# A graph layer with its columns in chunks of 8, 16, 16 and 24 tiles in place of eight chunks of 8

**Profile.** The page is one execution under the profiler, slowest core; times in us unless marked ns, Lnnn a source line. Parts: engine busy times, 40 slices in busy tenths (PEclk is TensorE's granted clock), DMA queues, the critical chain, the costliest instruction groups (busy, mean ns, idle before and its releaser), DMA issues.

```text
span 951.6 us, 12731 instructions
## 1 busy us (share of the span) xinstructions
PE 916.0 (96%) x4066; PEld 748.0 (79%) x4066; DVE 909.0 (96%) x1396; ACT 708.5 (74%) x1159; POOL 257.7 (27%) x167
## 2 busy tenths in 40 slices
PE   6999999999999999999999999999999999999991
PEld 5778888888888888888888888888888888777660
DVE  4799999999999999999999999999999999989994
ACT  6787777777777777777777777777777777677764
POOL 4754435232322322232132223213222222000000
PEclk9999999999999999999999999999999999999995
DMA  8079898888888887988888888888878889999941
GB/s 343 23 281 325 297 323 311 325 300 320 312 307 306 316 309 293 318 315 306 303 310 312 297 320 314 306 304 306 310 293 320 309 311 336 414 412 352 376 163 66
DMA packets 46930, 287.11 MB, mean 302 GB/s; under 512 B 5360, under 2 KB 5392, under 8 KB 14096
## 3 DMA queue, kind: packets, MB, share of 16 engines
q1 hardware_dynamic: 44560, 282.11, 80.9%
q10 hardware_dynamic: 2304, 4.20, 1.2%
HBM read 282.09 MB, written 4.19 MB: 301 GB/s over the span
## 4 chain that ended last, share of the span: by engine, by line
PE 87%; DVE 4%; issue 3%; ACT 2%; POOL 2%; DMA 1%; SPq 0%; DVEq 0%; ACTq 0%; POOLq 0%
PE bank L590 23%; PE bank L591 23%; PE bank L595 23%; PE bank L561 5%; PE bank L562 5%; PE bank L563 5%; ACT o_sb L338 2%; DVE lo_ring L393 2%; POOL scaled L232 1%; PE bank L537 1%; DVE stats L472 1%; PE bank L605 1%; POOL folded_sum L237 1%; DMA scaled<-W 1%; ACT scaled L290 0%
## 5 line engine op out<-in xcount | busy, mean ns | idle before, releaser
L322 ACT CAST hi_ring<-a_ring 128x1024 fp32r<-128x1024 f32 x512 | 535.8, 1058 | 193.8 <-PE bank L595 193.7
L393 DVE TENSOR_TENSOR lo_ring<-a_ring,hi_ring 128x1024 fp32r<-128x1024 f32 x512 | 639.0, 1283 | 1.6 <-ACT hi_ring L322 1.5
L590 PE MATMUL bank<-hi_ring,mix_lo 128*128 128x512 f32 x1024 | 402.4, 393 | 0.2 <-POOL mix_lo L244 0.2
L591 PE MATMUL bank<-hi_ring,mix_hi 128*128 128x512 f32 x1024 | 398.9, 390 | 0.0
L595 PE MATMUL bank<-lo_ring,mix_hi 128*128 128x512 f32 x1024 | 316.3, 390 | 4.7 <-DVE lo_ring L393 4.6
L232 POOL TENSOR_TENSOR scaled<-scaled 128x512 f32<-128x512 f32 x64 | 105.2, 1644 | 523.5 <-ACT scaled L290 310.3
L595 PEld LDWEIGHTS bank<-lo_ring,mix_hi 128*128 128x128 f32 x1024 | 191.5, 188 | 48.1 <-DVE lo_ring L393 8.2
L590 PEld LDWEIGHTS bank<-hi_ring,mix_lo 128*128 128x128 f32 x1024 | 192.3, 188 | 40.5 <-POOL mix_lo L244 0.7
L591 PEld LDWEIGHTS bank<-hi_ring,mix_hi 128*128 128x128 f32 x1024 | 192.3, 188 | 39.6 <-issue 0.5
L290 ACT ACTIVATE scaled<-bank,node 128x128 f32<-128x128 f32 x512 | 145.3, 368 | 8.9 <-PE bank L563 7.5
L412 DVE SCALAR_TENSOR_TENSOR part<-bank,node,part 128x128 f32<-128x128 f32 x384 | 108.7, 335 | 0.6 <-PE bank L563 0.6
(11 more groups left out here) (33 smaller groups left out, 218.4 us busy)
## 6 DMA issues: line engine op xcount, KB each, us to landing
a_ring<-adj SPq DMA_DIRECT2D x256, 1024.0 KB, 4.8
xT<-x_cols SPq DMA_DIRECT2D x16, 256.0 KB, 5.0
x_last<-x_cols SPq DMA_DIRECT2D x16, 256.0 KB, 9.0
x_blk<-x_rows SPq DMA_DIRECT2D x16, 256.0 KB, 7.4
out<-o_sb ACTq DMA_DIRECT2D x16, 256.0 KB, 3.9
scaled<-W SPq DMA_DIRECT2D x4, 256.0 KB, 4.6
w_sb<-W SPq DMA_DIRECT2D x1, 8.0 KB, 2.4
w1T_sb<-W1T SPq DMA_DIRECT2D x1, 8.0 KB, 5.3
```

What stands on the lines that cost most here:

```text
L322: nc.scalar.copy(hi_ring[:, g % RING], a_ring[:, i % AR, 2 * (pr % 2):2 * (pr % 2) + 2]).then_inc(hi_done, 1)
L393: nc.vector.tensor_tensor(lo_ring[:, g % RING], a_ring[:, i % AR, 2 * (pr % 2):2 * (pr % 2) + 2], hi_ring[:, g % RING], ALU.subtract).then ...
L590: nc.tensor.matmul(sums, mix_lo[:, c % 2, t], hi_ring[:, s, n], start=(t == 0), stop=False)
L591: nc.tensor.matmul(sums, mix_hi[:, c % 2, t], hi_ring[:, s, n], start=False, stop=False)
```

**Timings so far.**

- median of 3 runs: 954.8 us (953.26 to 954.87)
- profiled execution: 953.59 us, span 951.6 us
- PE busy (matmuls): 916.0 us, 96%
- VectorE (DVE) busy: 909.0 us, 96%
- ScalarE (ACT) busy: 708.5 us, 74%
- GpSimd (POOL) busy: 257.7 us, 27%
- low part of a pair (L393, DVE), 512 times: mean 1283 ns
- scaled sum into the mix (L412, DVE), 512 times: mean 335 to 337 ns
- drain of a unit (L447, DVE), 96 times: mean 677 ns
- folding sums (L232, L237, POOL), 64 times each: mean 1644 and 1482 ns
- PE waiting for the low part of a pair (L595 for L393): 4.6 us in all
- ACT waiting for PE to free the ring (L322 for L595): 193.7 us in all
- DMA, mean over the span: 302 GB/s

**Task.**

```python
# x (8192, 128), adj (8192, 8192), W1 (128, 16), W2 (16, 128, 128), b (16, 128), all float32
node = x @ W1
hw = jnp.einsum('nc,kcf->nkf', x, W2)
mix = jnp.einsum('nk,nkf->nf', node, hw)
y = x + jax.nn.relu(adj @ mix + node @ b)
m, v = jnp.mean(y, -1, keepdims=True), jnp.var(y, -1, keepdims=True)
out = (y - m) / jnp.sqrt(v + 1e-05)
```

**Change tried.** The columns are cut into chunks of 8, 16, 16 and 24 tiles, so a block of a chunk has 4, 8, 8 or 12 pairs, and each block is drained 4 times, not 8. The half tiles of the mix are placed by pairs, not by units: one every 2 pairs up to the 54th, then one every 3.25. VectorE's eight scaled sums of a tile stand together in one burst, and GpSimd waits with its sums of the next tile until VectorE has reached the burst. The high and low parts of x and of the mix are made for one tile at a time, not for four. The products of the second half of W2 come two tiles' steps after the first, not one. The ring of adjacency loads has 5 places, not 6, the rings of the last chunk's inputs have 2, not 4, and a block's residual and normalisation follow 9 to 15 pairs behind the block's last pair.

```diff
-COLS = 1024
-TC = COLS // P
-HT = TC // 2
-PAIRS = TC // 2
-AR = 6
+HT = 4
+CHUNKS = (8, 16, 16, 24)
+AR = 5
...
-XR = 4
+XR = 2
 LEAD = 22
+EARLY = 54
+BEHIND = 7
...
+    def pos(j):
+        if j < EARLY:
+            return 2 * (j - LEAD)
+        return 2 * (EARLY - LEAD) + 13 * (j - EARLY) // 4
+    def burst_at(tile):
+        return pos(2 * tile + 5) + BEHIND
+    step_at = {pos(j): j for j in range(STEPS)}
+    taken_at = {pos(j) + BEHIND: j for j in range(STEPS)}
+    burst_of = {burst_at(t): t for t in range(TILES)}
+    START = pos(0)
+    def drain_at(u):
+        for x in range(first[u + 1] + 4, first[u + 1] + 8):
+            if x in burst_of:
+                return x
+        return first[u + 1] + 5
...
 # GpSimd
-            for j in range(STEPS + 2):
-                if j % 2 == 1 and j // 2 < TILES:
-                    fold(j // 2)
-                if j % 8 == 3 and 1 <= (j + 5) // 8 < HALVES:
-                    lo_of_x((j + 5) // 8)
-                if j % 8 == 3 and j >= 11:
-                    lo_of_mix((j - 11) // 8)
+            for w in range(-5, TILES + 1):
+                if w < TILES and 0 <= burst_at(w) < PAIRS:
+                    pool.wait_ge(lo_done, burst_at(w) + 1)
+                if 0 <= w + 1 < TILES:
+                    fold(w + 1)
+                if w + 5 < TILES:
+                    lo_of_x(w + 5)
+                if w >= 1:
+                    lo_of_mix(w - 1)
...
 # ScalarE
+            for x in range(START + BEHIND, PAIRS + 16):
+                if 0 <= x < PAIRS:
+                    hi_part(x)
+                if x in taken_at:
+                    mix_step(taken_at[x])
...
+                if x - 3 in burst_of:
+                    hi_of_mix(burst_of[x - 3])
+                if x - 11 in ends:
+                    deviation(ends[x - 11])
+                if x - 13 in ends:
+                    normalise(ends[x - 13])
+                if x - 15 in ends:
+                    store(ends[x - 15])
...
 # VectorE
+            for x in range(START + BEHIND, PAIRS + 16):
+                if 0 <= x < PAIRS:
+                    lo_part(x)
+                if x - 1 in burst_of:
+                    complete(burst_of[x - 1])
+                if x in burst_of:
+                    combine(burst_of[x], 2)
+                    combine(burst_of[x], 3)
+                if x in drain_of:
+                    drain(drain_of[x])
+                if x - 9 in ends:
+                    residual(ends[x - 9])
+                    moments(ends[x - 9])
+                    variances(ends[x - 9])
+                if x - 11 in ends:
+                    scales(ends[x - 11])
...
 # TensorE
             def step_d(j):
-                if 0 <= j // 2 - 1 < TILES:
-                    products(j // 2 - 1, 2 + j % 2)
+                if j >= 4:
+                    products(j // 2 - 2, 2 + j % 2)
...
+            for x in range(START, PAIRS + 3):
+                if 0 <= x < PAIRS:
+                    u += x == first[u + 1]
+                    pair(x, u)
+                if x in step_at:
+                    step_a(step_at[x])
+                if x - 1 in step_at:
+                    step_d(step_at[x - 1])
+                if x - 2 in ends:
+                    turn(ends[x - 2])
+                if u >= LAST and x == first[u] + 8:
+                    bias_term(u - LAST)
```

More of the change, by code:

```diff
@@ L38, in graph_norm_kernel, with slot @@
     KV = K - KA
-    UNITS = CH * NB
-    TILES = CH * TC
-    HALVES = CH * 2
-    LAST = UNITS - NB
-    assert F == P and KB == 4 and KA == 8 and KV == 8
+    TILES = sum(CHUNKS)
+    HALVES = TILES // HT
+    PAIRS = TILES * NB // 2
+    QUADS = PAIRS // 2
+    LASTC = len(CHUNKS) - 1
+    UNITS = len(CHUNKS) * NB
+    LAST = UNITS - NB
+    STEPS = 2 * TILES + 4
+    assert F == P and KB == 4 and KA == 8 and KV == 8 and TILES * P == NB * ROWS
+    base = [sum(CHUNKS[:c]) for c in range(len(CHUNKS))]
+    first = []
+    where = []
+    for c, size in enumerate(CHUNKS):
+        for blk in range(NB):
+            first.append(len(where))
+            where += [(c, blk, base[c] + 2 * n) for n in range(size // 2)]
+    first.append(PAIRS)
+    chunk_end = [first[NB * (c + 1)] for c in range(len(CHUNKS))]
+    def pos(j):
[13 more added lines that the diff above has]
+        return first[u + 1] + 5
+    drain_of = {drain_at(u): u for u in range(UNITS)}
+    assert len(step_at) == STEPS and len(burst_of) == TILES and len(drain_of) == UNITS
+    def slot(tile):
+        return (tile - base[2]) % TILES if tile >= base[2] else tile + CHUNKS[2]
     with ExitStack() as ctx:
@@ L58, in graph_norm_kernel @@
             w2_lo = early.enter_context(nc.sbuf_tensor("w2_lo", [P, K, F], F32R))
+            xT = early.enter_context(nc.sbuf_tensor("xT", [P, 2, ROWS], F32))
         x_blk = sb("x_blk", [P, XR, QT * F])
         x_last = sb("x_last", [P, XR, ROWS])
[L61 to L64, removed]
+        fin = sb("fin", [P, 2, ROWS])
+        y_sb = sb("y_sb", [P, 2, QT, F])
+        o_sb = sb("o_sb", [P, 2, QT, F])
+        mix_hi = sb("mix_hi", [P, CHUNKS[2] + CHUNKS[3], F], F32R)
+        mix_lo = sb("mix_lo", [P, CHUNKS[2] + CHUNKS[3], F], F32R)
+        mix_raw = sb("mix_raw", [P, 2, F])
         xT_hi = sb("xT_hi", [P, 2, ROWS], F32R)
@@ L142, in bank_no @@
                 step = 2 * tile + q
[L143 to L147, removed]
+                return step + 1 + max(0, step - 4)
+            step = 2 * tile + q + 2
+            return min(step + 1, 2 * TILES) + step - 3
         block = ctx.enter_context(nc.Block())
@@ L194, in _ @@
                 load_adj(i)
[L195 to L206, removed]
+            halves, lasts, rows = 2, 0, 0
+            for i in range(AR, QUADS):
+                x = 2 * (i - AR) + 2
+                while halves < HALVES and x >= burst_at(HT * halves - 10) + 3:
+                    load_x(halves)
+                    halves += 1
+                if lasts < NB and x >= first[LAST + lasts - 1] + 4:
+                    load_last(lasts)
+                    lasts += 1
+                if rows < NB and x >= first[LAST + rows - 1] + 10:
+                    load_rows(rows)
+                    rows += 1
                 load_adj(i)
-            load_last(NB - 1)
-            for e in range(NB - 3, NB):
-                load_rows(e)
+            assert halves == HALVES and lasts == NB and rows == NB
             for s in range(2):
@@ L216, in _, with lo_of_x @@
             nc.gpsimd.memset(eps_sb[:], EPS)
-            nc.gpsimd.memset(ones[:], 1.0).then_inc(ones_set, 1)
+            nc.gpsimd.memset(ones, 1.0).then_inc(ones_set, 1)
             pool.wait_ge(ones_set, 1)
-            nc.gpsimd.affine_select(out=ident[:], in_=ones[:], compare_op=ALU.is_equal, fill=0.0, base=0,
+            nc.gpsimd.affine_select(out=ident[:], in_=ones, compare_op=ALU.is_equal, fill=0.0, base=0,
                                     pattern=[[-1, P]], channel_multiplier=1).then_inc(ident_set, 1)
-            def lo_of_x(h):
-                pool.wait_ge(xT_hi_done, h + 1)
-                nc.gpsimd.tensor_tensor(xT_lo[:, h % 2], xT[:, h % 2], xT_hi[:, h % 2],
+            def lo_of_x(tile):
+                h, n = tile // HT, slice(P * (tile % HT), P * (tile % HT + 1))
+                pool.wait_ge(xT_hi_done, tile + 1)
+                nc.gpsimd.tensor_tensor(xT_lo[:, h % 2, n], xT[:, h % 2, n], xT_hi[:, h % 2, n],
                                         ALU.subtract).then_inc(xT_lo_done, 1)
@@ L237, in fold, with lo_of_mix, hi_of_x @@
                 nc.gpsimd.tensor_tensor(folded_sum[:, tile % 2], sc[:, 0:2], sc[:, 2:4], ALU.add).then_inc(folded, 1)
[L239 to L244, removed]
-                                        ALU.subtract).then_inc(mix_lo_done, 1)
-            lo_of_x(0)
-            for j in range(STEPS + 2):
-                if j % 2 == 1 and j // 2 < TILES:
-                    fold(j // 2)
-                if j % 8 == 3 and 1 <= (j + 5) // 8 < HALVES:
-                    lo_of_x((j + 5) // 8)
-                if j % 8 == 3 and j >= 11:
-                    lo_of_mix((j - 11) // 8)
+            def lo_of_mix(tile):
+                pool.wait_ge(mix_hi_done, tile + 1)
+                nc.gpsimd.tensor_tensor(mix_lo[:, slot(tile)], mix_raw[:, tile % 2], mix_hi[:, slot(tile)],
+                                        ALU.subtract).then_inc(mix_lo_done, 1)
+            for w in range(-5, TILES + 1):
[7 more added lines that the diff above has]
+                    lo_of_mix(w - 1)
         @block.scalar
         def _(act):
-            def hi_of_x(h):
-                act.wait_ge(x_in[h % 2], 16 * (h // 2 + 1))
+            def hi_of_x(tile):
+                h, n = tile // HT, slice(P * (tile % HT), P * (tile % HT + 1))
+                if tile % HT == 0:
+                    act.wait_ge(x_in[h % 2], 16 * (h // 2 + 1))
                 if h >= 2:
-                    act.wait_ge(prod_done, bank_no(HT * (h - 1) - 1, 3))
```

(156 more changed lines are left out.)

16 lines of the change are left out of this document (5 added, 11 removed).

**Effect.** New time over old: 0.9821, so faster.

The changed kernel takes 936.77 us (median of 4 runs, 936.23 to 937.2) against 954.03 us before (median of 4 runs); the ratio is 0.9821, 95% interval 0.9808 to 0.9833. The span of the profiled execution fell from 951.6 to 934.8 us.

What follows compares the result with a forecast made beforehand. The prediction took TensorE, busy 100 of 100 us, to bound the steady stage, with gains only where it waits: 954.8 - 8 (last chunk's blocks) - 14 (tail) = 933, plus 3 added back, 936 us, range 923 to 952.

Steps and rivals of the forecast that it cites:

- everything ahead of the tail: Before the kernel's end work: 8 us off for about six blocks of the last chunk, 3 us added back.
- the same: Whole kernel: the outcome of neither faster nor slower, chance 0.05, beside faster 0.85 and slower 0.10.
- The steady stage can't shrink: Steady stage, 750 us: TensorE is never idle and keeps its matmul count, so better GpSimd timing gives only VectorE slack.
- The tail loses 14 us: After the last large matmul: 22.9 us before, some 8.5 with one block left, so 14 saved.
- The 4.0: Tail: the time from residual to store of the one block left, 4.0 us of some 8.5.
- 12 pairs per block leave one block at the end: Tail: four blocks finished one after the other before; with twelve pairs per block one is left, 14 us saved.
- Six blocks of the last chunk lose 8 us to VectorE: Last chunk: final drains 7.83 us apart against 6.5 of TensorE work; about six such blocks lose 8 us.
- Add back 3 us: First chunk: VectorE some 9 us against TensorE's 8.0; last chunk: adjacency needed at about 391 GB/s; 3 us added.
- The other side: First chunk's product steps wait 1 us at 32 steps, last chunk DMA-bound by 15 us: 980 us; slower 0.10.

**Why the time was right, and which steps behind it were not.**

The change gained 17.3 us, from 954.0 to 936.8, and the forecast was 936. The main cause that the runs show is the order in which the last chunk's blocks are finished: with that order alone put into the old kernel it took 940.4 us, 13.2 less than the 953.6 beside it. Its tail, from the last large matmul to the end, went from 22.9 to 10.3 us; the stretch from its first to its last pair gave 1.5 us. The second cause is the 12 pairs per block: with a last chunk of 8 tiles put back, the changed kernel took 941.9, 5.2 more. All the rest of the change (the mix by tiles, GpSimd's timing, fewer drains, smaller rings) shows no gain: the new order with all of it took 941.9 us, the new order alone 940.4. Where the pairs begin, a new stall took some of the gain back.

That 936.8 lies so near 936 is in part luck. For everything ahead of the tail the forecast took off 5 us, and the trace shows 2.3; in the tail two terms were off and cancelled. The gain is 1.8%: whoever counts as faster only what gains 2% has it as the same, to which the forecast gave 0.05, though 936 itself would be a gain of 2.0%.

- **The steady stage can't shrink, and GpSimd's timing and the drains only give VectorE slack.** Right. TensorE makes 450 and 451 records in the same 100 us before and after, while VectorE's busy time falls from 100 to 91.6 us. Without GpSimd's wait the kernel took 937.0, and with 32 drains more on top 937.5. That two engines showed 100% did not mean that both set the pace: in the old kernel no matmul waited for VectorE from 48 to 800 us, and that is the sign to read.
- **The tail loses 14 us.** Right in size: it fell from 22.9 to 8.4. The estimate added up one block's chain (drain 0.7, transposes 1.1, residual to store 4.0, store 2.5) and came to 8.5. Two of its terms were off, by about 0.5 us each, and cancelled. The 4.0 joined the residual of one block to the store of the block before it; in the old tail a block's own store came 6.1 to 9.0 us behind its residual, and in the changed kernel it comes 4.5 behind. The transposes took 1.1 us where the granted clock was 0.50, and take 0.65 now, at 1.00.
- **It does so because 12 pairs per block leave one block at the end.** This step failed as the reason. With blocks of 4 pairs and the new order the tail was 10.3 us, in the old kernel and in the changed one, so the order alone gave 12.6 of the 14.5 us, and the 12 pairs on top of it 1.9. No run has the 12 pairs with the old order; they may give more there. In the old order the residual came 12 pairs after a block's end and the store 24 after it, and four blocks queued up behind the last matmul. Their residuals lay 4.1 to 4.6 us apart, as each waited for a normalisation before it. With the residual, moments and variances made in one go 9 pairs after the block, two blocks of 4 pairs are left and their residuals lie 2.7 us apart, since VectorE works on the next block while ScalarE normalises.
- **Six blocks of the last chunk lose 8 us to VectorE.** Nearly right: they lost about 7. TensorE needs 6.75 us for a block, not 6.5: 24 matmuls at 0.227, the bias matmul 0.86 and the transposes 0.44 on the critical path. The bias matmul has plain float32 operands and costs nearly four times a large one of the split parts (0.86 against 0.227); the average of 179 records in 40 us hid that. The last six blocks took 7.8 to 8.0 us each. The stretch from the first to the last pair fell by 4.5 us, with 6 product matmuls (1.4 us) and one block's transposes moved into it and part of the slow clock inside it. At 12 pairs a block takes 17.7 us, which is TensorE's own time (72 matmuls at 0.227, 0.86, 0.44: 17.6), and VectorE is 94% busy.
- **Add back 3 us, for a dense first chunk and for the adjacency at 391 GB/s.** A loss came, but neither reason for it held. From 50 to 925 us TensorE waits for nothing, in the first chunk and in the last, where the DMA delivers 399 to 419 GB/s. The loss is a single one, at 40 to 50 us: VectorE has to make two subtractions ahead of a burst of scaled sums, TensorE waits 3.0 us for the burst, and with the wait its granted clock falls to 0.50, its level of 1.2 GHz, until about 50 us. There 13 large matmuls start 0.43 us apart, not 0.227, and 8 small ones take 1.57 us, not 0.8, which adds about 3.4 us. With ScalarE and VectorE 5 pairs behind TensorE's products, not 7, the wait was 1.2 us, the clock stayed at 1.00, and the kernel took 932.5 us. Moving that one burst ahead of the subtractions, with GpSimd's wait left behind them, did not help: the wait moved to ScalarE and GpSimd, and the kernel took 938.9. How the 4.3 us divide between the wait and the clock was not measured apart.
- **The other side, 980 us with a wait at each product step and a last chunk held up by the DMA.** It did not come: after the first burst TensorE waits neither for VectorE's bursts nor for the DMA.

The Trainium skill, "TensorE: Matmul & The Clock Gate", section "Part 1: The HAM clock gate", gives the array two rates, 1.2 GHz after idle time and 2.4 GHz when busy. The trace agrees: 0.43 and 0.227 us between large matmuls, and the lower level follows the 3.0 us wait.

**What to carry to other kernels.**

When two engines show 100%, look which of them ever waits for the other; relief for the other one gained nothing here, and the time lies where the pacing engine does wait. At the end of a kernel, count how many finished blocks still wait for their last steps when the main loop ends, and how far apart they then follow: here an order of instructions that finishes each block earlier and in one go gave 13 of 17 us, without any work taken away. Where a pipeline starts, every step of lead that the helpers must build up stands ahead of what the main engine needs next; here a lead of 5 pairs, not 7, gained 4.3 us.

**What was not expected of the hardware.**

- One idle stretch of 3 us cost TensorE about as much again: its granted clock was at 0.50 for some 6.8 us after it, until about 50 us, then at 1.00 up to the last large matmul. The price was not fixed: with a last chunk of 8 tiles the same wait was followed by 3.4 us at 0.50. After the wait of 1.2 us in the kernel with a lead of 5 pairs the clock did not fall.
- GpSimd's subtraction of one tile's low part took 0.45 us while VectorE read PSUM (at 21.7 us), and up to 5.16 us where it met VectorE's subtractions (at 302.9 us); its mean was 2069 ns with the wait, 1312 without it and 791 at 5 pairs behind. VectorE's own subtraction stayed within 1224 to 1239 ns on average in the three, but VectorE paid too where the two met: in the old kernel one subtraction beside GpSimd's sums took 1.72 us (at 298.9 us; the median is 1.21), and VectorE's sum of two 128x128 parts took from 0.28 to 0.83 us. The Trainium skill, "GPSIMD Engine Reference", section "1. Specifications", says that GpSimd shares its SBUF interfaces with VectorE and contends with instructions that have two SBUF inputs, as these subtractions have; the trace agrees, and both engines paid.
- The DMA kept up with TensorE at 408 GB/s over a whole 100 us, where its share was 1.01 and no wait of TensorE came of it.
